# Keys' negated form made on chip, and six statistics additions given to DMA, in a one-core recommender kernel

### What is the reference?

```python
def enc(W1, b1, g, be, W2, b2):
    h = gelu(ln(x @ W1.T + b1, g, be))
    return (h @ W2.T + b2).reshape(B, 4, 512)
qr, qi, kr, ki, vr, vi = ...          # six 512 x 512 projections of sr, si, split in heads
ar = einsum('bhnd,bhmd->bhnm', qr, kr) + einsum('bhnd,bhmd->bhnm', qi, ki)
ai = einsum('bhnd,bhmd->bhnm', qi, kr) - einsum('bhnd,bhmd->bhnm', qr, ki)
w = softmax(sqrt(ar**2 + ai**2 + 1e-8) * 64**-0.5)
out_r, out_i = w @ vr, w @ vi         # then W_o, superposition, tower
```

### Which lines change?

The projections no longer make and store the negated imaginary K. In attention ScalarE makes the upper half of `kk[:, h, 1]` as minus the lower half of `kk[:, h, 0]`, and VectorE makes its lower half as a copy of the upper, four instructions of 64 x 1024 each per chunk; those of the next chunk stand in each engine's order after `values` of this one. Four of twelve Q and K loads per chunk are gone, 512 KB each. In the encoders `BY_DMA` gives the additions of pairs 1, 2 and 3 of the second half's statistics (to `acc` and `acc2`) to DMA transfers with accumulation, which GpSimd issues, each after the one before has landed; VectorE waits for all of them before it adds pair 4. In the superposition nothing is changed by this diff.

```diff
--- before.py
+++ after.py
@@ -207,7 +207,7 @@
         STATS_AT = [{(0, M7, 3): (0,), (0, M7, 4): (1,), (0, M7, 5): (2,), (0, M7, 7): (3,), (0, M6, 0): (4,), (0, M6, 2): (5,),
                      (0, M6, 4): (6,), (0, M6, 6): (7,)},
                     {(0, M3, 7): (0,), (1, M2, 0): (1,), (1, M2, 1): (2,), (1, M2, 3): (3,), (1, M2, 4): (4, 5), (1, M2, 6): (6, 7)}]
-        BY_DMA = (0, 0)
+        BY_DMA = (0, 3)
 
         def dma_adds(n):
 
@@ -729,7 +729,7 @@
         s_landed = [m.sem(f"s_landed{i}") for i in range(2)]
         w_hi_done, w_lo_done = m.sem("w_hi_done"), m.sem("w_lo_done")
         s_hi_done, s_lo_done = m.sem("s_hi_done"), m.sem("s_lo_done")
-        mm_done, act_out, dve_out, neg_out = m.sem("mm_done"), m.sem("act_out"), m.sem("dve_out"), m.sem("neg_out")
+        mm_done, act_out, dve_out = m.sem("mm_done"), m.sem("act_out"), m.sem("dve_out")
         act_stored, dve_stored = m.sem("act_stored"), m.sem("dve_stored")
         nc.clear_and_free_semaphores(SPENT)
         SPENT.clear()
@@ -802,7 +802,7 @@
                     c = act.snap(c2 * 2 + u)
                     for g in range(2):
                         act.wait_ge(mm_done, c * 6 + (g + 1 + MM))
-                        act.wait_ge(act_stored, c * 48 + (16 * g + ST))
+                        act.wait_ge(act_stored, c * 32 + (16 * g + ST))
                         for f in range(4):
                             nc.scalar.activation(stage_a[:, f, :], banks[g][f][:], ACT.Identity,
                                                  bias=b_col[:, g, f:f + 1]).then_inc(act_out, 1)
@@ -811,12 +811,7 @@
                     act.wait_ge(mm_done, c * 6 + MM)
                     high_s(c + 1, 1 - u)
 
-                    act.wait_ge(dve_out, c * 16 + (8 + DO))
-                    act.wait_ge(act_stored, c * 48 + (32 + ST))
-                    nc.scalar.activation(stage_a[:], stage_d[:], ACT.Copy, scale=-1.0).then_inc(neg_out, 1)
-                    act.wait_ge(neg_out, c + 1)
-                    act.dma_start(qkv_out[bass.ds(c, 1), 6].rearrange("a p k j -> p (a k) j"), stage_a[:]).then_inc(act_stored, 16)
-            act.wait_ge(act_stored, CH * 48 + ST)
+            act.wait_ge(act_stored, CH * 32 + ST)
 
         @block.vector
         def _(dve):
@@ -849,8 +844,6 @@
                     for g in range(4):
                         dve.wait_ge(mm_done, c * 6 + (g + 3 + MM))
                         dve.wait_ge(dve_stored, c * 64 + (16 * g + ST))
-                        if g == 2:
-                            dve.wait_ge(neg_out, c + 1)
                         for f in range(4):
                             if g < 2:
                                 nc.vector.tensor_scalar(stage_d[:, f, :], banks[g % 2][f][:], b_col[:, 2 + g, f:f + 1], None,
@@ -933,7 +926,7 @@
         pair_done, masked_done, score_done = m.sem("pair_done"), m.sem("masked_done"), m.sem("score_done")
         step, mag_done, exp_done, apart_done = m.sem("step"), m.sem("mag_done"), m.sem("exp_done"), m.sem("apart_done")
         sum_done = m.sem("sum_done")
-        spread_done, cleared = m.sem("spread_done"), m.sem("cleared")
+        spread_done, cleared, negated, repeated = m.sem("spread_done"), m.sem("cleared"), m.sem("negated"), m.sem("repeated")
         av_done, o_hi_done, o_lo_done = m.sem("av_done"), m.sem("o_hi_done"), m.sem("o_lo_done")
         wo_done, out_done = m.sem("wo_done"), m.sem("out_done")
         stored = [m.sem(f"stored{i}") for i in range(2)]
@@ -959,7 +952,6 @@
                         part = slice(64 * comp, 64 * comp + 64)
                         sp.dma_start(q[part, half::2, :], rows(c, comp, half)).then_inc(q_landed[half], 16)
                         sp.dma_start(kk[part, half::2, 0, :], rows(c, 2 + comp, half)).then_inc(q_landed[half], 16)
-                        sp.dma_start(kk[part, half::2, 1, :], rows(c, (6, 2)[comp], half)).then_inc(q_landed[half], 16)
                 if waits:
                     sp.wait_ge(av_done, c * 8)
                 for comp in range(2):
@@ -972,13 +964,12 @@
             with sp.Fori(1, CH) as c:
                 load(c, True)
 
-        def chunks(eng, first, rest, tail=None):
+        def chunks(eng, first, rest, last):
 
             first(0)
-            with eng.Fori(1, CH) as c:
+            with eng.Fori(1, CH - 1) as c:
                 rest(c)
-            if tail:
-                tail()
+            last(CH - 1)
 
         @block.gpsimd
         def _(pool):
@@ -1024,7 +1015,17 @@
                     act.dma_start(attn_out[bass.ds(c, 1), comp].rearrange("a p f j -> p (a f) j"),
                                   stage[:, comp, :, :]).then_inc(stored[comp], 16)
 
+            def negative(c):
+
+                for i, (h, _) in enumerate(HEADS):
+                    act.wait_ge(q_landed[h % 2], (c + 1) * (4 * 16))
+                    if type(c) is not int or c:
+                        act.wait_ge(pair_done, c * 4 + (i - 3))
+                    heads = slice(h, h + 3, 2)
+                    nc.scalar.activation(kk[0:64, heads, 1, :], kk[64:P, heads, 0, :], ACT.Copy, scale=-1.0).then_inc(negated, 1)
+
             def first(c):
+                negative(c)
                 magnitudes(c)
 
                 for mat in range(2):
@@ -1033,13 +1034,21 @@
                 act.wait_ge(b_landed, 16)
                 values(c)
                 act.wait_ge(w_lo_done, 2)
+                negative(c + 1)
 
             def rest(c):
                 magnitudes(c)
                 outputs(c - 1)
                 values(c)
-
-            chunks(act, first, rest, lambda: outputs(CH - 1))
+                negative(c + 1)
+
+            def last(c):
+                magnitudes(c)
+                outputs(c - 1)
+                values(c)
+                outputs(c)
+
+            chunks(act, first, rest, last)
             for comp in range(2):
                 act.wait_ge(stored[comp], CH * 16 + ST)
 
@@ -1101,12 +1110,26 @@
                         nc.vector.tensor_tensor(o_lo[to, comp, h // 2, :], av_bank(h)[part, :],
                                                 o_hi[to, comp, h // 2, :].bitcast(F32), ALU.subtract).then_inc(o_lo_done, 1)
 
-            def whole(c):
+            def repeat(c):
+
+                for i, (h, _) in enumerate(HEADS):
+                    dve.wait_ge(q_landed[h % 2], (c + 1) * (4 * 16))
+                    if type(c) is not int or c:
+                        dve.wait_ge(pair_done, c * 4 + (i - 3))
+                    heads = slice(h, h + 3, 2)
+                    nc.vector.tensor_copy(kk[64:P, heads, 1, :], kk[0:64, heads, 0, :]).then_inc(repeated, 1)
+
+            def last(c):
                 scores(c)
                 softmax(c)
                 values(c)
 
+            def rest(c):
+                last(c)
+                repeat(c + 1)
+
             def first(c):
+                repeat(c)
                 scores(c)
                 softmax(c)
                 for mat in range(2):
@@ -1114,8 +1137,9 @@
                     nc.vector.tensor_tensor(w_lo[:, mat, :, :], stage[:, mat, :, :], w_hi[:, mat, :, :].bitcast(F32),
                                             ALU.subtract).then_inc(w_lo_done, 1)
                 values(c)
-
-            chunks(dve, first, whole)
+                repeat(c + 1)
+
+            chunks(dve, first, rest, last)
 
         @block.tensor
         def _(pe):
@@ -1123,8 +1147,10 @@
 
                 for i, heads in enumerate(HEADS):
                     if i % 2 == 0:
-                        pe.wait_ge(q_landed[heads[0] % 2], (c + 1) * (6 * 16))
-                    if type(c) is not int:
+                        pe.wait_ge(q_landed[heads[0] % 2], (c + 1) * (4 * 16))
+                    pe.wait_ge(negated, c * 4 + (i + 1))
+                    pe.wait_ge(repeated, c * 4 + (i + 1))
+                    if type(c) is not int or c:
                         pe.wait_ge(o_lo_done, c * 16 + (2 * i - 6))
                     for k, h in enumerate(heads):
                         for g in range(G):
@@ -1140,11 +1166,11 @@
 
             def values(c):
                 pe.wait_ge(v_landed, (c + 1) * 32)
-                if type(c) is not int:
+                if type(c) is not int or c:
                     pe.wait_ge(out_done, c * 8 + 4)
                 for hh in range(2):
                     pe.wait_ge(spread_done, c * 8 + (4 * hh + 4))
-                    if hh and type(c) is not int:
+                    if hh and (type(c) is not int or c):
                         pe.wait_ge(out_done, c * 8 + 8)
                     for g in range(G):
                         for j in range(4):
@@ -1171,7 +1197,7 @@
                     for f in range(4):
                         if comp and not k:
 
-                            pe.wait_ge(masked_done, CH * 4 if type(c) is int else c * 4 + (4 + f + 1))
+                            pe.wait_ge(masked_done, CH * 4 if type(c) is int and c == CH - 1 else c * 4 + (4 + f + 1))
```

(11 more changed lines are left out.)

### What did one profiled run look like?

One profiled execution on the slowest core, in us unless ns is written; L12 is line 12 of the kernel. 1 busy time (PEld: TensorE's weight loads), 2 busy tenths in 40 slices (PEclk: granted clock), 3 DMA queues, 4 the chain that ended last, 5 costly groups with the idle time before them and its releaser, 6 DMA issues. The chain is left out here.

```text
span 3038.0 us, 36423 instructions
## 1 busy us (share of the span) xinstructions
PE 2726.9 (90%) x13688; PEld 2218.3 (73%) x13688; DVE 1737.3 (57%) x2263; ACT 1136.9 (37%) x1614; POOL 279.4 (9%) x249
## 2 busy tenths in 40 slices
PE   7999899999999899979999993798879887878788
PEld 6888688888887688868888883576667666666666
DVE  5477766644587758442222223565546888888254
ACT  3434453224334542231112111342444455445254
POOL 1120213021301022000000000000003000002000
PEclk9999899999999899989999996898989998988899
DMA  8884469896955397463333337999942111123421
GB/s 284 212 228 155 120 169 253 282 265 151 235 209 132 95 257 232 130 242 139 150 153 138 138 148 193 221 231 217 242 160 83 42 44 51 44 100 108 146 108 41
DMA packets 207205, 497.40 MB, mean 164 GB/s; under 512 B 20530, under 2 KB 88114, under 8 KB 193012
## 3 DMA queue, kind: packets, MB, share of 16 engines
q1 hardware_dynamic: 179040, 376.05, 39.2%
q0 software_dynamic: 20848, 71.65, 12.8%
q10 hardware_dynamic: 7204, 48.24, 3.9%
HBM read 372.15 MB, written 98.57 MB: 155 GB/s over the span
## 5 line engine op out<-in xcount | busy, mean ns | idle before, releaser
L51 PE MATMUL enc_acc<-enc_b_hi,enc_w_hi 128*128 128x512 f32 x1792 | 704.7, 393 | 46.3 <-DVE enc_w_lo L574 23.8
L52 PE MATMUL enc_acc<-enc_b_lo,enc_w_hi 128*128 128x512 f32 x1792 | 701.8, 392 | 0.0
L53 PE MATMUL enc_acc<-enc_b_hi,enc_w_lo 128*128 128x512 f32 x1792 | 701.4, 391 | 0.0
L574 DVE TENSOR_TENSOR enc_w_lo<-enc_w_raw,enc_w_hi 128x1024 fp32r<-128x1024 f32 x224 | 291.2, 1300 | 386.1 <-ACT enc_w_hi L454 386.1
L454 ACT ACTIVATE enc_w_hi<-enc_w_raw 128x1024 fp32r<-128x1024 f32 x224 | 236.8, 1058 | 599.0 <-PE enc_acc L53 478.1
L51 PEld LDWEIGHTS enc_acc<-enc_b_hi,enc_w_hi 128*128 128x128 f32 x1792 | 339.1, 189 | 120.7 <-issue 38.4
L52 PEld LDWEIGHTS enc_acc<-enc_b_lo,enc_w_hi 128*128 128x128 f32 x1792 | 339.3, 189 | 71.2 <-issue 1.0
L53 PEld LDWEIGHTS enc_acc<-enc_b_hi,enc_w_lo 128*128 128x128 f32 x1792 | 339.1, 189 | 70.8
L51 PE MATMUL sup_bank<-sup_w_hi,sup_a_hi 128*128 128x512 f32 x512 | 213.0, 416 | 84.6 <-DVE sup_a_lo L1532 66.7
L51 PE MATMUL proj_acc<-proj_s_hi,proj_w_hi 128*128 128x512 f32 x512 | 200.4, 391 | 19.5 <-DVE proj_s_lo L831 19.5
L52 PE MATMUL sup_bank<-sup_w_lo,sup_a_hi 128*128 128x512 f32 x512 | 209.3, 409 | 0.0
(11 more groups left out here) (184 smaller groups left out, 4424.1 us busy)
## 6 DMA issues: line engine op xcount, KB each, us to landing
enc_w_raw<-in_w_enc SPq DMA_DIRECT2D x296, 512.0 KB, 4.4
enc_w_raw<-in_w_enc POOLq DMA_DIRECT2D x88, 512.0 KB, 7.4
qkv<-proj_stage_d SPq DMA_DIRECT2D x32, 1024.0 KB, 3.9
attn_kk<-qkv SPq DMA_DIRECT2D x64, 512.0 KB, 17.9
enc_block<-enc_block POOLq DMA_DIRECT2D x48, 512.0 KB, 12.2
qkv<-proj_stage_a ACTq DMA_DIRECT2D x24, 1024.0 KB, 3.9
proj_s_raw<-s SPq DMA_DIRECT2D x18, 1024.0 KB, 7.6
sup_a_raw<-attn SPq DMA_DIRECT2D x68, 256.0 KB, 3.2
```

The source lines that it names most:

```text
L51: nc.tensor.matmul(out, ah, bh, start=first, stop=False)
L52: nc.tensor.matmul(out, ah, bl, start=False, stop=False)
L53: return nc.tensor.matmul(out, al, bh, start=False, stop=last)
L574: nc.vector.tensor_tensor(w_lo[:, n % WS], in_slot(raw_index(g, p, i)), w_hi[:, n % WS].bitcast(F32), ALU.subtract).then_inc(w_lo_done, 1)
```

### How long did it take before?

| | before |
|---|---|
| time, median of 3 runs | 3038.11 us |
| profiled execution: its own time, its span | 3039.77 us, 3038.0 us |
| TensorE busy, its matmuls | 2726.9 us (90%), 13688 |
| VectorE, ScalarE, GpSimd busy | 1737.3, 1136.9, 279.4 us |
| DMA over the span | 497.40 MB, mean 164 GB/s |
| encoders, 355 to 366 us: TensorE and VectorE busy | 2.92 and 8.25 of 11 us |
| encoders, 344 to 355 us: the same | 7.66 and 8.37 of 11 us |
| projections, 1380 to 1840 us: TensorE busy, DMA share | 456.41 of 460 us, 0.36 |
| attention, one chunk's time, 2029 to 2076 us: TensorE, VectorE, ScalarE busy | 39.10, 27.21, 19.20 of 47 us |
| the same stretch: granted clock, DMA share, rate | 0.93, 1.00, 231 GB/s |

### What did the forecast say?

Transfers were taken to pace attention until the change left TensorE's chain plus copies, about 41 us a chunk; VectorE was the overloaded engine in the encoders' second normalisation. 3038 - 50 (attention) - 10 (encoders) = 2978 us, range 2955 to 3003.

### What happened to the run time?

Faster: a run takes 1.8% less time than it did.

| | before | after |
|---|---|---|
| time, median | 3037.59 us (3034.38 to 3038.53, 4 runs) | 2981.69 us (2980.15 to 2983.32, 4 runs) |
| profiled execution's span | 3038.0 us | 2978.4 us |

The ratio of after to before is 0.9818, 95% interval 0.9801 to 0.9835: the change takes 56 us off.

The account below looks back on a forecast made before the run.

Parts of the forecast that it names:

- attention and encoders, forecast at 60 us: Whole kernel: 50 us off in attention and 10 us in the encoders, taken from 3038 us.
- The transfers set the pace, at 231 GB/s: Attention: DMA engines busy throughout a 47 us chunk; dropping two of ten 1 MB transfers leaves 36 us of transfers.
- The chunk of 41 us: Attention after the change: TensorE's 37.5 us plus scores starting 3.3 us later, about 41 us a chunk.
- TensorE's own chain: Attention: TensorE's time per chunk without the load wait, 47 - 9.5 = 37.5 us.
- a wait of 9.5 us: Attention: TensorE's wait for Q and K loads in each of seven chunks, from 91.2 us less 24.9 us.
- 3.3 us a chunk: Attention: VectorE's 1.3 us copy lets scores start at about 2051.7 instead of 2048.4, 3.3 us later.
- the sum: Whole kernel: 3038 - 50 - 10 = 2978 us.
- 7 x 6 = 42 us, and 8 us at the start: Attention: seven chunks fall from 47 to about 41 us; some 8 us from smaller loads ahead of the first chunk.
- The projections gave nothing, as forecast: Projections: TensorE never starves (456.41 us busy of 460), so the dropped negation and store bring nothing.
- The forecast was 10 us: Encoders: six additions of 1.2 us and two waits of 2.6 us leave VectorE; 5 us per normalisation, twice.
- The landing came as forecast: Encoders: three serial rounds of DMA additions, near 12.2 us, starting at 323, land near 350 to 357 us.

### Why was the prediction right on the time, and where its steps were off?

The time was forecast as 2978 us and measured as 2981.69 us. That it came so near is in part luck: attention and encoders, forecast at 60 us, gave 53.1 us between the two profiled executions, and 5.4 us came from a stage of which nothing was expected.

**Main cause: four half-loads fewer ahead of the data that the scores wait for.** Before, an attention chunk was a loop: loads issued, 36.6 us until the second half of Q and K had landed, 8.7 us of scores and woven output blocks, then the next loads. TensorE waited 91.2 us for these loads, 53.4 us of it in chunks 1 to 7. After the change its score matmuls waited 49.3 us, 27.4 us of it in chunk 0 and in each later chunk 2.97 us for the copies. The pace, the mean over chunks 1 to 7, fell from 45.61 to 40.82 us a chunk, and attention's change alone brought the kernel from 3037.97 to 2993.07 us, 44.9 of the 56 us. With the four dropped loads issued again, into a tile that nothing reads, each behind its half of K, the kernel took 3016.19 us (43.93 us a chunk); issued last, behind everything awaited, it took 2998.16 us (41.75 us a chunk).

**"The transfers set the pace, at 231 GB/s" was half right.** In the 36.6 us up to the landing of the awaited half the DMA engines were full (shares of 1.05 to 1.07), and it is there that four loads fewer took time off: in the changed kernel the same stretch, from the first load's issue at 2030.4 us to ScalarE's negation from the second half at 2057.0 us, took 26.6 us. But the share of 1.00 was an average over a chunk. At its turn it was 0.29, because the next loads wait for the last scores; and with the extra loads last, the same stage moved 258 GB/s. The pace was that of the loop, not of a ceiling of 231 GB/s for the chunk's bytes. How much of the pace each part sets was not separated further: with the extra loads last, the last three chunks slip to as much as 44.3 us, so the ceiling is not far off.

**The chunk of 41 us was right (40.82), by two errors that cancel.** TensorE's own chain was taken as 37.5 us and is 36.3 us: with the copies made for chunk 0 alone and used in all later ones, which leaves that part of the computation out, a chunk took 36.3 us and TensorE was busy for 36.73 of 37 us. The 37.5 us were a chunk of 47 us less a wait of 9.5 us. The chunk was 45.6 us, and the wait 7.6 us: the 24.9 us that the prediction put before chunk 0's second half are the wait for its first half, and 12.95 us more are that for the second, so 53.4 us and not 66.3 us of the 91.2 us belong to the seven later chunks.

The copies were taken to cost 3.3 us a chunk and cost 4.5. The wait itself was sized well, 2.97 us, though the copy takes 0.68 us and not 1.3. What was missed is the clock behind the wait: in the four microseconds after the scores start again the granted clock is 0.65 on average, between its levels of 1.2 and 2.4 GHz, and a matmul of 512 columns takes 0.63 us for 0.39. The rest of the 4.5 us, 1.6 us, goes with it, and the same trace shows it by a chunk in which the clock stayed: there the wait was 2.97 us as well, the granted clock behind it was 1.00, and that chunk took 39.4 us, counted from square root to square root on ScalarE, 3.1 us above 36.3 and not 4.5. Here are the two stretches in the windows of the changed kernel, with the clock fallen and, in the last line, with the clock kept:

```profile
2013.00:2017.00 4.00, 1.03 (x28) 0.57 (x30) 3.88 (x7) 3.98 (x5) 0.00 (x0) 1.00 1.07 219
2017.00:2021.00 4.00, 4.00 (x93) 2.78 (x82) 2.61 (x5) 1.70 (x2) 0.00 (x0) 0.65 1.03 217
...
2057.00:2061.00 4.00, 3.55 (x106) 2.53 (x110) 3.39 (x6) 3.29 (x3) 0.00 (x0) 1.00 1.03 217
```

**The gain before the copies gave part of it back was larger than the sum had it.** With the copies made for chunk 0 alone the kernel took 2949.98 us, 88 us below before, where the prediction's terms come to 84.5 us (7 x 9.5, 8 and 10); the copies give back 31.7 us, where it had 7 x 3.3 = 23 us.

**"7 x 6 = 42 us, and 8 us at the start" came out as 35.6 and 10.1 us.** The chunk of before was read as 47 us from one pair of window bounds; its steady pace was 45.6 us, so a chunk gave 4.8 us, not 6. The start gave 2 us more.

**The projections gave nothing, as forecast:** 502.4 us in both traces, with a store and a negation less per chunk.

**The encoders: size and wait were near, and a collision was missed.** The forecast was 10 us, because VectorE would be freed of six additions but would wait, before pair 4, for three rounds of additions by DMA, which would land near 350 to 357 us. The encoders' change alone gave 6.9 us (3031.03 us against 3037.97 us, interval 4.6 to 10.3 us), and taking it out of the changed kernel cost 11.4 us, so 10 us lies between. The landing came as forecast, 354.6 us, though by luck: the prediction's own terms, a start at 323 us and three rounds of 12.2 us, give 359.6 us; the first round went out at 317.9 us, 5 us earlier, and the three took 36.7 us. VectorE came to pair 4 at 352.5 us and started it at 355.21 us, 4.9 us earlier than before, of which it had been 1.7 us ahead already when the first addition went out. What ended its wait by the trace was ScalarE's square, 0.6 us behind the last landing (in the second normalisation pair 4 starts at 988.99 us, behind a landing at 988.4 us); with the four extra loads issued last in attention, a change that doesn't touch the encoders, it was the addition by DMA itself (pair 4 at 356.47 us, where before had 360.13).

What the forecast left out came ahead of pair 4. VectorE had prepared the weight tile there at 342.1 us instead of 352.7 us, 10.6 us ahead (1.7 us of it from before the first addition); then a normalising subtraction of 1.22 us took 6.74 us while GpSimd subtracted two pairs of tiles in 5.41 us. These two had queued behind GpSimd's waits for the rounds of additions. In the trace of before such subtractions came singly and lengthened a VectorE instruction to 3.37, 2.59, 2.54 and 2.63 us. That the collision lengthens the instruction is read from the traces; it was not tried by itself. By these numbers it can have cost little at pair 4: without it VectorE would have come there some 5.5 us earlier and, if the landings stayed as they are, waited for the last addition until 354.6 us. The Trainium skill, "Trainium Architecture — The Big Picture", section "What this means for kernel authors", says that VectorE and GpSimd contend for a shared pair of SBUF ports, and that it is an exclusive lock; by that rule a VectorE instruction waits as long as GpSimd holds it, and the trace agrees (6.74 us beside 5.41 us).

**5.4 us were not forecast at all:** the superposition, which the change doesn't touch, took 440.0 us instead of 445.4 us. It comes with attention's change: 440.7 us with that alone, 445.7 us with the encoders' change alone. Why is open.

### What carries over to other kernels?

A DMA share near 1.00 over a whole loop doesn't say that bandwidth is the limit: look at short windows for the turn of the loop, and ask what has to land before the compute that releases the next loads; a load moved behind that point costs less than one ahead of it. When loads are replaced by copies on chip, the copies go onto the compute path: place them where their engine has finished early, and count the lower clock after TensorE's wait as well as the wait. When work is handed to another queue, look for two things: when its last piece lands, since that can be the next limit even where the trace names another engine for the wait, and what stands behind it in GpSimd's queue, since it may then come bunched, beside VectorE's busiest stretch.

### What did the runs show of the hardware that was not expected?

- A copy of 64x1024 fp32 on VectorE, between partition halves of SBUF, took 0.68 us, where the two-input subtractions of 128x1024 took 1.22 us: about half for the same count per partition. The Trainium skill, "VectorE: DVE Perf Modes", section "The perf-mode tier table (the rule you actually need)", has a one-source copy in fp32 from SBUF at twice the rate of an operation on two tensors; the trace agrees.
- A wait of 3 us on TensorE cost about 4.5 us, since the granted clock fell behind it (0.65 over the next four microseconds). It did not fall each time: in one chunk of the changed kernel a wait of the same 2.97 us left it at 1.00, and that chunk took 39.4 us where the others of steady pace took 40.8. In the kernel whose copies are made once it stayed at 1.00 through the steady chunks.
- In the superposition VectorE stood still twice for nothing that the profile shows, 4.4 us in all before L1565, in the kernel before, and 4.9 us with the encoders' change alone; in the changed kernel and in every other kernel tried with attention's change it did not. The intervals from one L1565 to the next of 15.5 and 15.4 us became 13.4 and 13.2 us. The code of that stage is the same, and what stood ahead of it differs; the cause stays open.
